# Second feed-forward product with its weights stationary, third layer's keys for two batches at once, and a new order on all engines

### Which function is being tuned?

```python
h = _mha(_ln(x, ln1_g, ln1_b), _ln(x, ln1_g, ln1_b), mq_w, mq_b, mk_w, mk_b, mv_w, mv_b, causal=True)
x = x + h @ m_proj_w + m_proj_b
h = _mha(_ln(x, ln2_g, ln2_b), x_e, cq_w, cq_b, ck_w, ck_b, cv_w, cv_b, causal=False)
x = x + h @ c_proj_w + c_proj_b
h = jax.nn.relu(_ln(x, ln3_g, ln3_b) @ f_w1 + f_b1) @ f_w2 + f_b2   # f_w1 256 x 1024, f_w2 1024 x 256
return x + h
```

### What was edited?

In the second feed-forward product the weights become the stationary operand and the hidden activations of two batches stream, 512 columns in a run. The sums then come out with features on the partitions: ScalarE copies each half (Fe) into a new buffer Ft, and TensorE turns it back for each batch by four transposes of 128 x 128 (Fx), before the residual is added (y). In SELF the keys of two batches are computed together, in two halves of the features, each a run of 512 columns, and copied out with one ScalarE instruction for each half. The hidden activations' buffer is taken at the first activation, no longer at the first matmul, and the key buffer at Kh, no longer at K. The order of all engines (WANT, AT) is replaced as a whole; three of its lines stand here.

```diff
-    ("F2", "FFN"): (885.4, 0, 894.17, 0, 932.46, 0, 960.78, 0, 985.58, 0, 1010.38, 0, 1035.18, 0, 1059.98, 0, 901.09, 0, 906.76, 0, 942.11, 0, 966.91, 0, 991.71, 0,
...
+    ("F2", "FFN"): (883.61, 0, 895.39, 0, 926.09, 0, 953.74, 0, 976.09, 0, 1001.34, 0, 1020.59, 0, 1042.84, 0, 900.51, 0, 904.35, 0, 934.65, 0, 959.74, 0, 981.65, 0,
...
+    ("Fx", "FFN"): (932.49, 940.35, 957.58, 969.24, 984.21, 990.21, 1009.9, 1009.46, 1041.11, 1030.43, 1052.78, 1050.62, 1060.09, 1062.73, 1113.1, 1112.66),
...
-            ln=.98, lng=2.85, F1=1.28, T=.44, Th=.48, Tl=.58, Q=1.42, Qh=.72, Ql=.77, Fa=.57, Fv=.67, Hl=2.53, F2=2.97, wb=.81, Wd=.65, wa=.08, wg=.8, Wh=.52, Wl=1.43, qs=.57, qm=.1, qa=.6, qw=1.25)
+            ln=.98, lng=2.85, F1=1.28, T=.44, Th=.48, Tl=.58, Q=1.42, Qh=.72, Ql=.77, Fa=.57, Fv=.67, Hl=2.53, F2=2.56, Fe=.58, Fx=.445, wb=.81, Wd=.65, wa=.08, wg=.8, Wh=.52, Wl=1.43, qs=.57, qm=.1, qa=.6, qw=1.25)
...
+def key_batches(i): return both(i) if layer_of(i) == "SELF" else (i,)
+
+
+def key_halves(i): return halves(i) if layer_of(i) == "SELF" else (0,)
...
-        self.ring = {"Q": Slots(4), "KH": Slots(2), "K0": Slots(1), "PU": Slots(8), "Vp": Slots(2), "cT": Slots(2),
+        self.ring = {"Q": Slots(4), "KH": Slots(2), "K0": Slots(1), "Ft": Slots(1), "PU": Slots(8), "Vp": Slots(2), "cT": Slots(2),
...
-            users = [("Q", i, g) for g in parts] + ([(n, x, 0) for n in "KV" for x in two] if self_ else [])
+            users = [("Q", i, g) for g in parts] + ([("K", pair, g) for g in parts] + [("V", x, 0) for x in two] if self_ else [])
...
                 for k in (2 * u, 2 * u + 1):
                     add("PE", "F1", k, after=x_t + [("Wl", "F1", u)] + ([("F1", i, k - 1)] if k % 2 else []),
-                        rings=[("MI", ("F1", i, k), [("Fv", i, k)])] + ([] if k % 2 else [("PU", ("F", i, u), [("Hl", i, u)]), ("KH", ("H", i, u), [("F2", i, u)])]))
-                    add("ACT", "Fa", k, after=[("F1", i, k), ("wa", "F1", u)])
+                        rings=[("MI", ("F1", i, k), [("Fv", i, k)])] + ([] if k % 2 else [("PU", ("F", i, u), [("Hl", i, u)])]))
+                    add("ACT", "Fa", k, after=[("F1", i, k), ("wa", "F1", u)] + ([("Fa", i, k - 1)] if k % 2 else []), rings=[] if k % 2 else [("KH", ("H", i, u), [("F2", i, u)])])
                     add("DVE", "Fv", k, after=[("Fa", i, k)])
                 add("POOL", "Hl", u, after=[("Fv", i, 2 * u), ("Fv", i, 2 * u + 1)])
                 add("PE", "F2", u, after=[("Hl", i, u), ("Wl", "F2", u)] + ([("F2", i, u - 1)] if u else []),
-                    rings=[] if u else [("MI", ("F2", x, 0), [("y", x, 0)]) for x in two])
-            last = ("F2", pair, 3)
+                    rings=[] if u else [("MI", ("F2", i, h), [("Fe", i, h)]) for h in range(2)])
+            if i == pair:
+                for h in range(2):
+                    add("ACT", "Fe", h, after=[("F2", i, 3)] + ([("Fe", i, 0)] if h else []), rings=[] if h else [("Ft", i, [("Fx", x, 0) for x in two])])
+            add("PE", "Fx", after=[("Fe", pair, 0), ("Fe", pair, 1)], rings=[("MI", ("Fx", i, 0), [("y", i, 0)])])
+            last = ("Fx", i, 0)
...
                 behind = [("F1", 5 * B - 2, 7)] if layer == "L3" else []
-                add("PE", "K", after=ctx + [ready_of(layer, 1)] + behind, long=1.42 if self_ else .9 if layer == "L3" else None,
-                    rings=[("MI", ("K", i, 0), [("K0", i, 0)]), ("K0", i, [("Kl", i, 0)]),
-                           ("KH", ("K", i), [("B", x, u) for x in key_users(i) for u in range(units(i))])])
-                add("ACT", "K0", after=[("K", i, 0)] + ([("wa", layer, 1)] if self_ else []))
-                add("ACT", "Kh", after=[("K0", i, 0)])
+                for g in key_halves(i) if i in (pair, first) and not (self_ and i != pair) else ():
+                    add("PE", "K", g, after=ctx + [ready_of(layer, 1)] + behind + ([("K", i, 0)] if g else []), long=1.275 if self_ else .9 if layer == "L3" else None,
+                        rings=[("MI", ("K", i, g), [("K0", i, g)])])
+                    add("ACT", "K0", g, long=.58 if self_ else None, after=[("K", i, g)] + ([("K0", i, 0)] if g else []) + ([("wa", layer, 1)] if self_ else []),
+                        rings=[] if g else [("K0", i, [("Kl", x, 0) for x in key_batches(i)])])
+                add("ACT", "Kh", after=[("K0", pair if self_ else i, g) for g in key_halves(i)],
+                    rings=[("KH", ("K", i), [("B", x, u) for x in key_users(i) for u in range(units(i))])])
                 add("DVE", "Kl", long=2.0 if layer == "L1" else None, after=[("Kh", i, 0)])
...
-        K0 = [sb(f"K0{i}", [128, 2, 256]) for i in range(1)]
+        K0 = [sb(f"K0{i}", [128, 2, 512]) for i in range(1)]
         KH = [sb(f"KH{i}", [128, 2, 4, 256], f32r) for i in range(2)]
         PU = [sb(f"PU{i}", [128, 2, 512]) for i in range(8)]
+        Ft = [sb(f"Ft{i}", [128, 2, 512]) for i in range(1)]
...
-            def K(i):
-                m, layer, n = bankM("K", i), layer_of(i), keys(i)
-                empty("K", i)
-                src = ctx_ready(i)
+            def K(i, half):
+                m, layer, n = bankM("K", i, half), layer_of(i), keys(i)
+                empty("K", i, half)
+                if layer == "SELF":
+                    x_ready(i)
+                    src, n = xT_of(i), 2 * S
+                else:
+                    src = ctx_ready(i)
                 w.wait_ge(*w_ready(layer, 1))
-                for g in range(2):
+                for g in (half,) if layer == "SELF" else range(2):
+                    at = 0 if layer == "SELF" else 256 * g
                     for c, (cw, cx) in enumerate(parts_of(layer)):
                         for k in range(2):
-                            t = e.matmul(m[:, g * 256:g * 256 + n], wv(layer, cw, 1)[:, k, 128 * g:128 * g + 128], src[:, cx, k, 0:n],
+                            t = e.matmul(m[:, at:at + n], wv(layer, cw, 1)[:, k, 128 * g:128 * g + 128], src[:, cx, k, 0:n],
                                          start=(c == 0 and k == 0), stop=(c == len(parts_of(layer)) - 1 and k == 1))
                 t.then_inc(sem["K"])
...
                 hs = H_of(i, u)
                 w.wait_ge(sem["pool"], pool_ops["Hl", i, u])
                 w.wait_ge(*w_ready("F2", u))
-                for x in (i, i + 1):
+                for h in range(2):
                     if not u:
-                        empty("F2", x)
-                    for q in range(2):
-                        for k in range(2):
-                            for c, (ch, cw) in enumerate(PARTS):
-                                at = 256 * (x - i) + 128 * q
-                                t = e.matmul(bankM("F2", x)[:, 256 * q:256 * q + 256], hs[:, ch, k, at:at + 128], wv("F2", cw, u)[:, k, :],
-                                             start=(u == 0 and k == 0 and c == 0 and q == 0), stop=(u == 3 and k == 1 and c == 2 and q == 1))
+                        empty("F2", i, h)
+                    for k in range(2):
+                        for c, (cw, ch) in enumerate(PARTS):
+                            t = e.matmul(bankM("F2", i, h), wv("F2", cw, u)[:, k, 128 * h:128 * h + 128], hs[:, ch, k, :],
+                                         start=(u == 0 and k == 0 and c == 0), stop=(u == 3 and k == 1 and c == 2))
                 t.then_inc(sem["F2"])
+
+            def Fx(i):
+                m, ft = bankM("Fx", i), Ft[slot("Ft", even(i))]
+                empty("Fx", i)
+                w.wait_ge(sem["Fe"], max(nth("Fe", even(i), h) for h in range(2)))
+                for q in range(2):
+                    for h in range(2):
+                        at = 256 * (i - even(i)) + 128 * q
+                        t = e.transpose(m[:, 256 * q + 128 * h:256 * q + 128 * h + 128], ft[:, h, at:at + 128], ident[:, :])
+                t.then_inc(sem["Fx"])
...
-            def K0e(i):
-                m, n, was = bankM("K", i), keys(i), ring["K0"].before[i]
+            def K0e(i, half):
+                m, n, was = bankM("K", i, half), keys(i), ring["K0"].before[i]
                 if was is not None:
-                    w.wait_ge(sem["Kl"], nth("Kl", was))
-                w.wait_ge(sem["K"], nth("K", i))
+                    w.wait_ge(sem["Kl"], max(nth("Kl", x) for x in key_batches(was)))
+                w.wait_ge(sem["K"], nth("K", i, half))
                 w.wait_ge(sem["d_cst"], N_CST)
                 if layer_of(i) == "SELF":
                     w.wait_ge(sem["wa"], nth("wa", "SELF", 1))
-                for g in range(2):
-                    if layer_of(i) in TERNARY:
-                        t = e.activation(K0_of(i)[:, g, :], m[:, g * 256:g * 256 + n], ACT.Identity, bias=bk(layer_of(i), g), scale=mean_of(1))
-                    else:
-                        t = e.activation(K0_of(i)[:, g, :], m[:, g * 256:g * 256 + n], ACT.Identity, bias=bk(layer_of(i), g))
```

(95 more changed lines are left out.)

### Where does the old version spend its time?

One profiled execution on the slowest core, in us unless ns is written; L12 is line 12 of the kernel. 1 busy time (PEld: TensorE's weight loads), 2 busy tenths in 40 slices (PEclk: granted clock), 3 DMA queues, 4 the chain that ended last, 5 costly groups with the idle time before them and its releaser, 6 DMA issues.

```text
span 1260.4 us, 41823 instructions
## 1 busy us (share of the span) xinstructions
PE 1205.6 (96%) x18188; PEld 977.4 (78%) x18188; DVE 1032.0 (82%) x1749; ACT 788.5 (63%) x1225; POOL 751.3 (60%) x879
## 2 busy tenths in 40 slices
PE   6999999999999999999999999999999999899997
PEld 6777777777777878777788777877899898777775
DVE  5888898999999999878888989888445337998896
ACT  5667767766766765665567666776233333777664
POOL 4854577877766684763543646435576568635514
PEclk9999999999999999999999999999999999999999
DMA  6401100010100000000000000101000000000003
GB/s 244 121 16 35 44 18 27 9 35 19 30 27 3 2 10 3 28 19 2 3 2 3 18 18 3 34 11 36 17 1 17 1 9 26 9 10 18 10 3 135
DMA packets 16078, 33.88 MB, mean 27 GB/s; under 512 B 2039, under 2 KB 6423, under 8 KB 15895
## 3 DMA queue, kind: packets, MB, share of 16 engines
q1 hardware_dynamic: 15895, 31.21, 7.7%
HBM read 27.01 MB, written 4.19 MB: 25 GB/s over the span
## 4 chain that ended last, share of the span: by engine, by line
PE 65%; DVE 21%; ACT 5%; POOL 4%; issue 3%; DMA 1%; POOLq 0%; SPq 0%; DVEq 0%; ACTq 0%
DVE s_nm L1546 9%; PE ps L1224 7%; PE ps L1239 7%; PE ps L1193 7%; PE ps L1041 7%; PE ps L1212 6%; PE ps L1156 6%; PE ps L1094 5%; PE ps L1053 4%; PE ps L1066 4%; DVE s_Os L1553 2%; ACT s_PU L1390 2%; DVE s_KH L1500 2%; PE ps L1030 2%; PE ps L1114 2%
## 5 line engine op out<-in xcount | busy, mean ns | idle before, releaser
L1546 DVE TENSOR_REDUCE s_nm<-ps 128x8 fp32r<-128x960 f32 (+1 forms) x352 | 397.3, 1161 | 42.2 <-PE ps L1094 24.1
L1390 ACT ACTIVATE s_PU<-ps 120x1024 f32<-120x1024 f32 (+1 forms) x288 | 281.9, 1024 | 107.2 <-PE ps L1171 106.7
L1156 PE MATMUL ps<-s_Qs,s_KH 32*120 32x256 f32 (+2 forms) x4608 | 190.4, 288 | 9.4 <-DVE s_nm L1546 4.8
L1742 POOL TENSOR_TENSOR s_Os<-s_Os,s_Rc 128x512 f32<-128x512 f32 x80 | 87.0, 1087 | 169.2 <-DVE s_Rc L1561 164.9
L1156 PEld LDWEIGHTS ps<-s_Qs,s_KH 32*120 32x120 f32 (+1 forms) x4608 | 154.6, 179 | 37.6 <-issue 15.7
L1193 PE MATMUL ps<-s_PU,s_Vp 120*32 120x256 f32 x2048 | 134.5, 384 | 5.3 <-DVE s_Vp L1530 1.2
L1094 PE MATMUL ps<-s_KH,s_Qs 32*128 32x240 f32 x3072 | 127.8, 290 | 9.0 <-DVE s_nm L1546 3.0
L1681 POOL TENSOR_TENSOR s_xs<-s_xs,s_rowv 128x512 f32<-128x512 f32 x96 | 125.9, 1312 | 15.6 <-ACT s_nt L1286 3.8
L1553 DVE STREAM_TRANSPOSE s_Os<-ps 128x512 f32<-128x512 f32 x160 | 112.1, 703 | 25.6 <-PE ps L1193 15.4
L1212 PE MATMUL ps<-s_W,s_oT 128*128 128x256 f32 x896 | 125.0, 288 | 2.6 <-POOL s_oT L1702 1.7
L1041 PE MATMUL ps<-s_xT,s_W 128*128 128x512 f32 (+1 forms) x544 | 124.8, 368 | 2.5 <-DVE s_xs L1582 1.0
(11 more groups left out here) (101 smaller groups left out, 2310.3 us busy)
## 6 DMA issues: line engine op xcount, KB each, us to landing
s_cf<-ctx_t SPq DMA_DIRECT2D x32, 240.0 KB, 2.6
s_ws<-weights SPq DMA_DIRECT2D x28, 256.0 KB, 2.7
s_nt<-x_t SPq DMA_DIRECT2D x16, 256.0 KB, 2.9
s_xs<-x_nat SPq DMA_DIRECT2D x8, 512.0 KB, 7.7
out<-s_xs SPq DMA_DIRECT2D x16, 256.0 KB, 2.8
s_rowv<-rows SPq DMA_DIRECT2D x6, 512.0 KB, 3.8
s_mi<-mask SPq DMA_DIRECT2D x8, 3.8 KB
s_who<-who SPq DMA_DIRECT2D x1, 128.0 KB, 2.5
```

Source lines behind the costliest of these rows:

```text
L1156: t = e.matmul(banks[j][0:n, wide * x:wide * x + wide], kz[row[j], lk, g, c, k0:k0 + n], q[row[j], lq, g, qs_], start=(x == 0 and y_ == 0) ...
L1390: t = e.activation(P_of(i, k)[0:n, :, :], pair("B", i, k)[0:n, :, :], ACT.Exp, scale=0.25)
L1546: e.tensor_reduce(o, v, AX.X, ALU.max, negate=True).then_inc(sem["max"])
L1742: e.tensor_tensor(o[:, :, 0:16], o[:, :, 0:16], rc.to_broadcast([128, 32, 16]), ALU.mult).then_inc(sem["pool"])
```

### How long did it take before?

| what | value |
|---|---|
| time, median of 3 | 1260.28 us (1260.14 to 1262.71) |
| profiled execution, its own time | 1262.15 us |
| its span | 1260.4 us |
| PE (TensorE matmul) busy | 1205.6 us, 96% |
| DVE (VectorE) busy | 1032.0 us, 82% |
| ACT (ScalarE) busy | 788.5 us, 63% |
| POOL (GpSimd) busy | 751.3 us, 60% |
| chain that ended last, share by engine | PE 65%, DVE 21%, ACT 5%, POOL 4% |

### What did the forecast say?

TensorE was taken to bound the kernel. Second product -12, transposes +8 and keys -2.5 made -6.5 us; with -9.8 for the order, 1260.3 fell to about 1244 us, range 1236 to 1256.

### Did it help?

New time over old: 0.9975, so close to no change.

The changed kernel takes 1258.45 us (median of 12 runs, 1257.14 to 1262.61) beside 1261.78 us of the kernel before in the same runs: ratio 0.9975, 95% interval 0.9967 to 0.9984. That is 3.2 us faster, where 16 were forecast. The profiled execution took 1261.51 us; its mean granted clock of 0.990 is the lowest of the 12, while the profiled execution of the kernel before had 0.998. So the two profiles compare an execution at a low clock with one at a high clock.

What follows compares the result with a forecast made beforehand.

Steps and rivals of the forecast that it cites:

- runs of 512 columns in the second product: Feed-forward second product: 384 matmuls of 512 columns replace 768 of 256; 15.7 us saved over 32 stages, taken as 12.
- turning the sums back: Feed-forward stage: 64 new transposes on TensorE cost at most 0.155 us each, 9.9 us in all, taken as 8.
- the keys of two batches together: Third layer: keys go from 192 to 96 matmuls, saving up to 4 us, taken as 2.5.
- the new order: Whole kernel: the changed instruction order wins only from TensorE's idle time, 9 to 10 us, booked as 9.8.
- TensorE bounds the kernel: Whole kernel: TensorE busy 1205.6 of 1260.4 us, never idle in the feed-forward stage; matmul time removed there shortens the end.
- The step: Feed-forward products: a 256-column matmul costs 0.127 us, a 512-column one 0.213; one stage falls from 3.05 to 2.56 us.
- the other reading: Feed-forward second product: cost goes by length, 116 ns more for 256 more columns, so the gain is some 2 us.
- the border into the last layer and in its drain: Last layer's start and end: most of the order's gain; TensorE idle 9.8 us from 1090 to 1240, 7.4 at the end.

### Why the time fell by 3 us and not by 16

**Main cause.** Two parts of the forecast did not come. The order and the keys together, forecast at 12.3 us, gave 3.0: with the old form of the second product put back alone, new order and new keys kept, the kernel took 1258.88 us, 0.9976 of the kernel before, where the whole change is 0.9975. By the same run the new second product with its turning, forecast at 4 us, is worth nothing: its longer runs save 4.2 us and the transposes they need take that back. The larger part of the miss is the first, 9 us of 13.

| term | forecast, us | what the runs show, us |
|---|---|---|
| runs of 512 columns in the second product | -12 | -4.3 by the times, -4.2 by the profile |
| turning the sums back | +8 | +3.0 by the times, +3.9 by the profile |
| the keys of two batches together | -2.5 | about -1.1, an estimate |
| the new order | -9.8 | what is left of -3.0 with the keys: about -2 |
| sum | -16.3 | -3.3, measured and by the profile's figures |

What stands under the new order holds all else that changed with it too: the buffers that are taken later and the smaller DMA scratch (512 in place of 1024). They were not run apart.

**That TensorE bounds the kernel, above all in the feed-forward stage, so that every matmul microsecond removed there comes off the end: right in the first half, too strong in the second.** From the first to the last start of the second product TensorE is busy for 198.8 of 198.9 us before and for all of 198.9 after. What was added there showed in full: cutting the long runs in two made it 203.1 us and the kernel 4.3 us longer. What was taken away did not: without copies and transposes TensorE was busy 5.7 us less in this stretch, but waited 1.8 us, 1.6 of them once for GpSimd, so the stretch fell by 3.9 and the kernel by 3.0. With the old second product under the new order it waits 1.3 us there in the same way.

**That a run of 512 columns costs 0.213 us and saves 41 ns over two of 256, 12 us in all: wrong.** Starts of successive groups give 0.119 to 0.124 us for a matmul of 256 columns and 0.228 to 0.236 for one of 512. With each long run cut in two under the same weights, all else equal, the kernel took 4.3 us more, 11 ns for each of 384 runs (2.5 to 6.1 us by the intervals; 4.2 by the length of the second product's stretch, 203.1 us beside 198.9). The step failed on how busy time was read. The second product's busy time was taken as its true cost, and the rest of the window was left to the first product. But a group's busy time holds the tail of its last matmul, in which the next group already runs (24 matmuls "3.14 us" long, the next one starting after 2.98); the groups' busy times summed to 107.9 us in a window of 99.2, and taking all 8.7 us off one of them made the long runs look 9% cheaper than they are. The true price of the long run could be had from the trace of the kernel before: its first product already used runs of 512, 12 of them in 1004.37 - 1001.57 = 2.80 us, 0.233 each. With 32 x (24 x 0.122 - 12 x 0.231) the forecast would have been 5 us. The forecast also had the other reading beside it, 116 ns more for 256 more columns, and put its gain at some 2 us. With its own 0.127 that reading gives 2 x 0.127 - 0.243 = 11 ns a run, 4.2 us, which is what came. That it fits so well is in part luck, for 0.127 holds some of the tail.

The Trainium skill, TensorE: Matmul & The Clock Gate, section Back-to-back issue gap, gives N / 2.4 plus 2.5 ns for the gap of an isolated matmul of N columns at full clock, so by estimate 216 ns for 512 and 109 for 256. This case's 0.228 to 0.236 and 0.119 to 0.124 us are 6 to 14% longer, but stand in nearly the same ratio: by that rule the longer run saves a small constant, 2.5 ns, and here it saves 11. The section's other figure, about 131 ns sustained for 512 columns with their weight loads, is not borne out here; the measured 0.228 to 0.236 decides.

**That the 64 transposes cost 8 us: too much, the sign right.** Four hold TensorE for 0.36 us, and the group behind them is 0.07 us longer (six matmuls from 988.78 to 990.25 directly behind four transposes, 1.47 us, and from 993.43 to 994.83 behind other matmuls, 1.40). Leaving copies and transposes out took 5.7 us of work off TensorE in the stretch of the second product, 0.41 for each of the 14 groups in it, and so by estimate some 6.5 for all 16. The stretch fell by 3.9 us and the kernel's time by 3.0 (0.7 to 5.3 by the intervals), because TensorE then waited, and at a mean clock of 0.991 beside 0.994, which by the price of the clock below is another 2 us. With the 4.2 us of the long runs, 3.0 to 3.9 us makes the zero that was measured.

**That the keys save 2.5 us: too much, by what can be said without a run of their own.** At the 11 ns measured for a long run of the second product, 96 runs save 1.1 us, an estimate. Their group fell from 27.9 to 26.1 us of TensorE's busy time, but the first figure holds a group of 12 that took 2.76 us at the low clock; another execution of the kernel before has 26.7. The run that undid the keys had its key pieces ordered by hand and was 10 us slower than the one with the new keys, with 15.5 us of idle time of TensorE between 400 and 720 us where the changed kernel has 9.0. This tells of the order, not of the keys.

**That the new order wins 10 us, from TensorE's idle time alone and above all at the border into the last layer and in its drain: wrong, and the largest part of the miss.** The change without its second product, so order and keys, gives 3.0 us (ratio 0.9976, 0.9965 to 0.9987), at a mean clock of 0.993 beside 0.996; by the price of the clock below it would be some 5 at the same clock. The idle time was not the store the forecast took it for: it fell by 1.9 us in all between the profiles, by 2.2 in the first 200 us and by nothing between 200 and 720. Nor was it the only one: the same 1324 matmuls between the first and the last start of the second product kept TensorE busy for 198.8 us in the old order and 197.5 in the new one. And the place was another. In two executions at a clock of 0.996 the second product started 2.7 us earlier under the new order (878.7 and 881.4 us, keys included), and behind it only 0.7 us were gained; in the profile of the changed kernel itself, at 0.990, the stretch behind the last start of the second product was no shorter than before (180.5 us beside 179.8). Nothing in the trace of before bore the 10 us; idle time on an engine that is 96% busy was counted as if a fifth of it had to be recoverable. Which piece of the order wins what stays open.

**What the forecast had no term for:** the granted clock. The kernel before ran at a mean of 0.996, the changed one at 0.994, and other kernels with its order at 0.991 to 0.994; by the spread within one kernel 0.0055 of clock is 4 us. So 1 to 2 us of the new order's gain went to it. In all five profiles with the new order, and in none of the three with the old one, the clock fell to half for 3 to 7 us near 1085 us, at the border into the last layer. Which piece of the order brings it down was not isolated.

### What carries over to other kernels?

Price a matmul by the distance from its group's first start to the next group's first start, not by the group's busy time; when busy times sum to more than the window, the excess belongs to all groups. Before moving to longer runs, look for a place where the kernel already uses them: the same matrix unit, operand type and length give the price for nothing. Before turning an operand round, price what the turning back costs: here the longer runs saved 11 ns for each of 384 instructions, the sums had to be turned back by 16 groups of transposes, and the two came to zero. Do not book idle time of an engine that is 96% busy as gain without naming the waits that go. And an order of instructions that was fitted to one form of the work is not always an independent part: the old keys and the old second product put into the new order by hand made the kernel 7 us slower than the kernel before, both new products put into the old order 12.6, while the old second product alone went into the new order without loss (0.9976).

### What was not expected of the hardware?

The clock fell to half for nearly 7 us in the changed kernel at 439 us, with TensorE 96% busy in the 34 us ahead (86 matmuls in 7 us, 142 in the next 7). Such falls stood near 1085 us in all five profiles of kernels with the new order and near 440 us in four of them, and in none of the three with the old one, so they seem to belong to the order of the work and not to chance alone. In the last 9 us ahead of the fall at 439 us TensorE was idle for 1.2 us; the kernel with its runs cut in two was so too and kept its clock there, so this idle time alone does not make the fall. A mean clock of 0.990 in place of 0.996 made one and the same kernel some 4 us longer. The group behind four transposes took 0.07 to 0.09 us longer than elsewhere, whichever product it was: 2.83 us behind transposes and 2.74 to 2.76 behind other matmuls for 12 runs of 512 columns, 1.47 and 1.40 for six.
